# A single load of the second batch's x, mask casts among the first moments, and final sums on TensorE and VectorE

### What is the reference?

```python
def layer_norm(x, gamma):
    return (x - mean(x)) / sqrt(var(x) + EPS) * gamma

# attention and graph, per sequence, HEADS, DHEAD = 16, 64
xn = layer_norm(x, gamma_in)
q, k, v = heads(xn @ Wq) * scale, heads(xn @ Wk), heads(xn @ Wv)
attn = softmax(where(causal_mask, mask_value, q @ k.T))
out = attn @ v
adj = clip(attn + eye(n), 0.0, 1.0)
deg = sum(adj, axis=-1, keepdims=True)
feats = v
for l in range(GNN_DEPTH):                       # 2
    h = adj @ (feats @ gnn_w[l] + gnn_b[l]) / deg
    feats = gelu(h + feats)
out = out + feats @ lin_w + lin_b
attn_out = layer_norm(merge_heads(out) @ Wo, gamma_out)

# experts, DIM, HID, E, TOP_K = 128, 352, 8, 2
def ffn(x):
    probs = softmax(rmsnorm(x) @ router_weight.T)
    topk_w, topk_idx = top_k(probs, TOP_K)       # weights brought to a sum of 1
    moe_out = sum over the token's two experts of
              weight * ((silu(gate) * up) @ down_weight[e].T)
    return x + alpha * moe_out

x = x + attn_out(layernorm(x))
x = x + ffn(layernorm(x))
```

### What was edited?

The load of x for batches 1 to 15 is split: batch 1 gets a load and a semaphore of its own, issued behind the large weights, and the others stay in the old place; VectorE waits for the first in batch 0 and for the second in batch 1. The casts of `pick` and `mask` go in two halves between the steps of the first norm, where they used to stand after `x_low`. Rows of `pairs` are numbered with the partition outermost, so that a partition's part of a chunk lies in one piece of 4 KB. The final sums leave GpSimd: VectorE adds chunks 0, 1 and 2 in the last three rounds of the expert loop, and chunk 6 and half of chunk 7 behind it; TensorE adds chunks 3, 4 and 5 and the other half of chunk 7 as products with the identity, summed in PSUM and copied by ScalarE.

```diff
             sp.dma_start(wvt[:, :, :], wvT.rearrange("(g p) d -> p g d", p=P)).then_inc(w_fold, 16)
+            sp.dma_start(x_all[:, TILES:2 * TILES, :], xv[:, TILES:2 * TILES, :]).then_inc(w_x1, 16)
             sp.wait_ge(k_pads, 1)
...
-            sp.dma_start(x_all[:, TILES:, :], xv[:, TILES:, :]).then_inc(w_x, 16)
+            sp.dma_start(x_all[:, 2 * TILES:, :], xv[:, 2 * TILES:, :]).then_inc(w_x, 16)
...
-            pv = pairs[0:ROWS, :].rearrange("(t p c) d -> p t c d", p=P, c=CHOICES)
+            pv = pairs[0:ROWS, :].rearrange("(p t c) d -> p t c d", p=P, c=CHOICES)
...
             all_rows(DONE)
             for k in range(CHUNKS_DONE):
                 fetch(k)
-            for k in range(2):
-                store(k)
+            for n in range(3):
+                store(chunk(BY_DVE[n]), d_sum, n + 1)
+            store(chunk(BY_PE[0]), a_sum, 1)
             all_rows(STEPS)
-            for k in range(CHUNKS_DONE, CHUNKS_OUT):
-                fetch(k)
-            for k in range(2, CHUNKS_OUT):
-                store(k)
+            fetch(FINAL)
+            store(chunk(BY_DVE[3]), d_sum, 4)
+            store(chunk(BY_PE[1]), a_sum, 2)
+            store(chunk(BY_PE[2]), a_sum, 3)
+            store(FINAL_DVE, d_sum, 5)
+            store(FINAL_PE, a_sum, 4)
...
-                nc.gpsimd.iota(ids[:, :, :], pattern=[[P * CHOICES, BATCHES * TILES], [1, CHOICES]], base=0,
-                               channel_multiplier=CHOICES)
+                nc.gpsimd.iota(ids[:, :, :], pattern=[[CHOICES, BATCHES * TILES], [1, CHOICES]], base=0,
+                               channel_multiplier=BATCHES * TILES * CHOICES)
...
-            d_st.wait(pool, last, 11)
-            for n, k in enumerate(BY_POOL):
-                total(k, n)
...
+            def total(t, k, n):            # TensorE
+                pe.wait_ge(w_got[k], 16)
+                if n >= 4:
+                    pe.wait_ge(a_sum, n - 3)
+                o = bank[n % 4][:, 0:(t.stop - t.start) * DIM]
+                product(o, ident[:, :], got[:, t, 0, :], True, False)
+                product(o, ident[:, :], got[:, t, 1, :], False, False)
+                product(o, ident[:, :], x_all[:, t, :], False, True).then_inc(s_sum, 1)
+
+            for n, k in enumerate(BY_PE):
+                total(chunk(k), k, n)
+            total(FINAL_PE, FINAL, len(BY_PE))
...
+            def total(t, n):               # ScalarE
+                act.wait_ge(s_sum, n + 1)
+                copy(x_all[:, t, :], bank[n % 4][:, 0:(t.stop - t.start) * DIM].rearrange(
+                    "p (t d) -> p t d", d=DIM)).then_inc(a_sum, 1)
...
                 if before is None:
                     small_weights()
+                    dve.wait_ge(w_x1, 16)
+                if before is not None and routed is None:
                     dve.wait_ge(w_x, 16)
...
                     routed(j)
+                    if j in AMONG_STEPS:
+                        n = AMONG_STEPS[j]
+                        total(chunk(BY_DVE[n]), BY_DVE[n], n)
 
             dve.wait_ge(w_x0, 16)
-            for i in range(5):
-                norm_step(0, i)
+            norm_step(0, 0)
+            norm_step(0, 1)
+            mask_casts(0)
+            norm_step(0, 2)
+            norm_step(0, 3)
+            norm_step(0, 4)
+            mask_casts(1)
             low_weights(0)
             norm_step(0, 5)
             low_weights(1)
             dve.wait_ge(w_gin, 16)
             x_low(0)
-            mask_casts()
             before_cast()
...
             sorted_stage()
-            for n, k in enumerate(k for k in range(CHUNKS_OUT) if k not in BY_POOL):
-                total(k, n)
+            total(chunk(BY_DVE[3]), BY_DVE[3], 3)
+            total(FINAL_DVE, FINAL, len(BY_DVE))
```

More of the change, by code:

```diff
@@ L237, in build_program @@
         got = sb("got", [P, BATCHES * TILES, CHOICES, DIM])
-        w_x0, w_x, w_small, w_fold = sem("w_x0"), sem("w_x"), sem("w_small"), sem("w_fold")
+        w_x0, w_x1, w_x, w_small, w_fold = sem("w_x0"), sem("w_x1"), sem("w_x"), sem("w_small"), sem("w_fold")
         w_gin, w_raw = sem("w_gin"), [sem(f"w_raw{i}") for i in range(3)]
@@ L292, in build_program @@
         w_got = [sem(f"w_got{i}") for i in range(CHUNKS_OUT)]
-        d_sum, p_sum, d_part, p_part = sem("d_sum"), sem("p_sum"), sem("d_part"), sem("p_part")
+        d_sum, d_part, s_sum, a_sum = sem("d_sum"), sem("d_part"), sem("s_sum"), sem("a_sum")
         s_tz, a_zh, d_zlo = Signal(sem("s_tz"), 1), Signal(sem("a_zh"), 1), Signal(sem("d_zlo"), 1)
@@ L335, in used_before, with chunk @@
             return (j - slot + RING - 1) // RING
-        BY_POOL = (4, 5)
+        BY_PE, BY_DVE, FINAL = (3, 4, 5), (0, 1, 2, 6), CHUNKS_OUT - 1
+        AMONG_STEPS = {STEPS - 1: 0, STEPS: 1, STEPS + 1: 2}
+        FINAL_PE = slice(FINAL * CHUNK, FINAL * CHUNK + CHUNK // 2)
+        FINAL_DVE = slice(FINAL * CHUNK + CHUNK // 2, CHUNKS_OUT * CHUNK)
+        def chunk(k):
+            return slice(k * CHUNK, (k + 1) * CHUNK)
         block = ctx.enter_context(nc.Block())
@@ L402, in fetch, with store @@
                 sp.dma_start(got[:, t, :, :], pv[:, t, :, :]).then_inc(w_got[k], 16)
[L404 to L409, removed]
+            def store(t, by, n):
+                sp.wait_ge(by, n)
                 sp.dma_start(ov[:, t, :], x_all[:, t, :]).then_inc(w_out, 16)
@@ L438, in _ @@
                 fetch(k)
-            for k in range(2):
-                store(k)
+            for n in range(3):
+                store(chunk(BY_DVE[n]), d_sum, n + 1)
+            store(chunk(BY_PE[0]), a_sum, 1)
             all_rows(STEPS)
-            for k in range(CHUNKS_DONE, CHUNKS_OUT):
-                fetch(k)
-            for k in range(2, CHUNKS_OUT):
-                store(k)
-            sp.wait_ge(w_out, 16 * CHUNKS_OUT)
+            fetch(FINAL)
[4 more added lines that the diff above has]
+            store(FINAL_PE, a_sum, 4)
+            sp.wait_ge(w_out, 16 * (len(BY_PE) + len(BY_DVE) + 2))
         @block.gpsimd
@@ L546, in rows_out @@
                     zout[:, j % RING, :], None, bounds_check=ROWS - 1, oob_is_err=False).then_inc(w_row[j % RING], 16)
[L548 to L554, removed]
             def gate_up_low(b):
@@ L1349, in _ @@
             sorted_stage()
+            def total(t, n):
+                act.wait_ge(s_sum, n + 1)
+                copy(x_all[:, t, :], bank[n % 4][:, 0:(t.stop - t.start) * DIM].rearrange(
+                    "p (t d) -> p t d", d=DIM)).then_inc(a_sum, 1)
+            for n, k in enumerate(BY_PE):
+                total(chunk(k), n)
+            total(FINAL_PE, len(BY_PE))
         @block.vector
@@ L1359, in low_weights, with mask_casts @@
                                        ALU.mult, ALU.subtract).then_inc(k_low, 1)
-            def mask_casts():
+            def mask_casts(a):
                 dve.wait_ge(k_ident, 1)
[L1363 to L1371, removed]
+                rows = slice(a * DHEAD, (a + 1) * DHEAD)
+                V.tensor_copy(pick[rows, 0, 0:DHEAD], ident[rows, rows])
+                V.tensor_copy(pick[rows, 1, DHEAD - 1:P - 1], ident[rows, rows])
+                V.tensor_copy(pick[rows, 1, 0:DHEAD - 1],
+                              ident[rows, a * DHEAD:a * DHEAD + 1].to_broadcast([DHEAD, DHEAD - 1]))
+                done = V.tensor_copy(mask[rows, :, :, :],
+                                 maskf[rows, a, :, :].unsqueeze(2).to_broadcast([DHEAD, 2, TILES, DHEAD]))
+                if a == 1:
+                    done.then_inc(k_casts, 1)
             def before_cast():
@@ L1998, in routed, with total @@
                     table_rest(j - 29)
-            def total(k, n):
-                t = slice(k * CHUNK, (k + 1) * CHUNK)
+            def total(t, k, n):
                 dve.wait_ge(w_got[k], 16)
```

### What did one profiled run look like?

How to read it: one execution, slowest core, us unless ns; L and a number is a source line. 1 busy time by engine, 2 the same in 40 slices (tenths; PEclk the granted TensorE clock), 3 DMA queues, 4 the chain that set the end, 5 groups by cost and what they waited for, 6 DMA issues and landing times.

```text
span 1104.8 us, 28275 instructions
## 1 busy us (share of the span) xinstructions
PE 1047.9 (95%) x8576; PEld 852.4 (77%) x8576; DVE 870.1 (79%) x3624; ACT 781.6 (71%) x2176; POOL 510.2 (46%) x658
## 2 busy tenths in 40 slices
PE   4899999999999999999999999999999999999993
PEld 3777777777777777777777777878787777999993
DVE  4767888797979797979797979797979697767546
ACT  3758686868687878777778786868777776666651
POOL 4424335363636363626272727272626261656444
PEclk9899999999999999999999999999999999999997
DMA  6990000000000000000000000000000012222227
GB/s 182 406 315 1 1 10 11 8 10 8 10 8 10 8 10 8 10 8 10 8 10 8 10 8 10 8 10 8 10 8 10 1 38 73 66 64 74 59 66 232
DMA packets 51813, 50.04 MB, mean 45 GB/s; under 512 B 20569, under 2 KB 43099, under 8 KB 51760
## 3 DMA queue, kind: packets, MB, share of 16 engines
q1 hardware_dynamic: 47440, 40.91, 12.2%
q0 software_dynamic: 4320, 8.47, 2.3%
HBM read 21.23 MB, written 28.58 MB: 45 GB/s over the span
## 4 chain that ended last, share of the span: by engine, by line
PE 61%; DVE 28%; issue 5%; ACT 2%; DMA 2%; SPq 2%; DVEq 0%; POOLq 0%
PE bank L653 50%; DVE eb L1461 6%; DVE nmax L1446 6%; DVE ea L1458 3%; PE bank L796 2%; PE bank L1028 2%; DVE dT L1475 1%; PE bank L757 1%; DVE aT L1480 1%; PE bank L770 1%; PE bank L771 1%; PE bank L773 1%; ACT f1T L1178 1%; DVE z L1495 1%; DMA x_all<-in_x 1%
## 5 line engine op out<-in xcount | busy, mean ns | idle before, releaser
L516 POOL TENSOR_TENSOR ea<-ea,wgt 128x256 f32<-128x256 f32 x128 | 78.2, 611 | 317.4 <-DVE wgt L1470 297.8
L1446 DVE TENSOR_REDUCE nmax<-bank 128x1 f32<-128x128 f32 (+1 forms) x512 | 149.3, 346 | 68.5 <-PE bank L653 68.5
L1120 ACT ACTIVATE gt<-bank 128x512 f32<-128x512 f32 (+1 forms) x256 | 111.7, 493 | 39.3 <-PE bank L773 38.5
L1152 ACT ACTIVATE ea<-bank,nmax 128x128 f32<-128x128 f32 x256 | 96.2, 376 | 59.5 <-DVE nmax L1446 36.8
L518 POOL TENSOR_TENSOR eb<-eb,wgt 128x512 f32<-128x512 f32 x128 | 132.7, 1037 | 0.0
L1461 DVE SCALAR_TENSOR_TENSOR eb<-idw,ssum,eb 128x256 f32<-128x256 f32 x256 | 126.1, 530 | 0.0
L1152 ACT ACTIVATE eb<-bank,nmax 128x256 f32<-128x256 f32 x256 | 123.6, 483 | 0.0
L653 PE MATMUL bank<-gt,vnat 128*64 128x256 f32 (+1 forms) x1024 | 111.2, 336 | 11.3 <-ACT gvT L1120 10.5
L653 PE MATMUL bank<-qk 64*128 64x128 f32 (+1 forms) x1024 | 113.3, 341 | 0.0
L653 PEld LDWEIGHTS bank<-gt,vnat 128*64 128x64 f32 x1024 | 68.3, 136 | 56.8 <-issue 35.0
L544 POOL DMA_INDIRECT pairs<-zout,zin x71 | 69.9, 984 | 80.0 <-DVE zout L1964 67.7
(11 more groups left out here) (237 smaller groups left out, 3103.9 us busy)
## 6 DMA issues: line engine op xcount, KB each, us to landing
slots<-gu_lo SPq DMA_DIRECT2D x33, 520.0 KB, 14.9
zin<-slots SPq DMA_DIRECT2D x71, 65.0 KB, 1.8
got<-pairs SPq DMA_DIRECT2D x8, 512.0 KB, 6.8
zin<-in_guT SPq DMA_DIRECT2D x14, 216.0 KB, 2.9
raw_gu<-in_guT SPq DMA_DIRECT2D x8, 352.0 KB, 3.4
out<-x_all SPq DMA_DIRECT2D x8, 256.0 KB, 2.7
pairs<-zout,zin POOLq DMA_INDIRECT x71
dn<-in_downT SPq DMA_DIRECT2D x2, 512.0 KB, 15.8
```

The source lines that it names most:

```text
L516: nc.gpsimd.tensor_tensor(ea[:, s], ea[:, s], wgt[:, s, 0:2].unsqueeze(2).to_broadcast([P, 2, P]), ALU.mult)
L1120: return nc.scalar.activation(o, i, ACT.Copy, **more)
L1152: done = nc.scalar.activation(e[:, s, a, :], score_bank(n, a)[:, TILE_SCORES[t]], ACT.Exp, bias=nmax[:, s, i:i + 1], accum_out=ssum[:, s, ...
L1446: done = V.tensor_reduce(nmax[:, n % 3, i:i + 1], score_bank(n, a)[:, TILE_SCORES[t]], X, ALU.max, negate=True)
```

### How fast was the old version?

| What | Value |
|---|---|
| time, median of 3 runs | 1107.71 us (1106.59 to 1108.69) |
| profiled execution: time, span | 1106.61 us, 1104.8 us |
| busy PE, DVE, ACT, POOL | 95%, 79%, 71%, 46% of the span |
| granted TensorE clock, mean | 0.99 |
| `x_all<-in_x`, batches 1 to 15: issued, time to landing | 18.66 us, 9.7 us |
| VectorE idle for it in batch 0 | 7.64 us |
| last matmul of the experts ends | 1088.2 us |
| `got<-pairs`, 512 KB: time to landing (shortest, median, longest of 8) | 4.0, 6.8, 10.3 us |
| `out<-x_all`, 256 KB: time to landing (shortest, median, longest of 8) | 2.3, 2.7, 3.5 us |

### What happened to the run time?

Run time went down by 1.0%.

The changed kernel takes 1097.59 us (median of four runs: 1095.42, 1097.30, 1097.87 and 1324.41) against 1108.2 us before (median of four runs). The ratio is 0.9898, with a 95% interval of 0.9876 to 0.9921: about 1% faster, and 0.3 us from the forecast 1097.9 us. The run of 1324.41 us, whose TensorE clock was granted at only 0.752, is left out of the ratio; the median of the other three is 1097.30.

The account below looks back on a forecast made before the run. The long middle was taken as bound by TensorE and left alone; only the first 31 us and last 16 counted. 1107.7 - 7.0 (start) - 2.8 (end) = 1097.9 us, range 1094.5 to 1101.5.

Parts of the forecast that it names:

- About 7 us of waiting come off at the start, and they last: Start: batch 1's x lands long before VectorE needs it; of its 7.64 us wait about 7 go, lasting to the end.
- the small weights: Start: the wait left for VectorE, ended at 20.63 us before; one more issue in the queue may move it 0.5 to 0.9 us.
- The mask casts count for nothing: Start: the casts fill VectorE's idle time before GpSimd's powers; they held TensorE up 0.2 us at most, so nothing is counted.
- The end gains 2.8 us: End: last store goes out near 1098.3 against 1101.1 us, with the same 2.7 us landing, so 2.8 us less.
- the last fetch would leave 0.9 us earlier: End: fetch, behind a store waiting for a sum, leaves near 1092.5 instead of 1093.36 and lands about 4 us later, at 1096.5.
- The copy of the last half: End, behind the last fetch's landing: the last half takes 1.2 us of products and 0.5 us of copy.
- a chunk on TensorE: End: each of TensorE's three chunks costs three products of 512 columns, about 2.3 us, all done by 1096.
- The way to be slower: Expert steps: scattered `pairs` writes lengthen the scatter 2 us or more at eight ring turns, 16 us, about 1114; slower 0.03.

### Why was the prediction right, and which terms were off?

**What made the kernel faster.** The main cause is that VectorE no longer waits for one large load of x in the first batch (7.64 us idle before). With the split of that load as the only edit, the kernel took 1099.36 us against 1108.81 (ratio 0.9912, interval 0.9893 to 0.9931); the whole change, at 1097.59 us, has 0.9898. Batch 1 then starts at 76.52 us instead of 85.01, 8.5 us earlier, and the whole change starts it at 76.41. The second cause is the end: with the new final sums and the new numbering of `pairs`, but the old start, the kernel took 1104.81 us (ratio 0.9973, interval 0.9958 to 0.9987), and the stretch from the last expert result to the end went from 16.2 to 12.9 us.

**About 7 us of waiting come off at the start, and they last.** This step was right. The moments of batch 1 started 7.14 us earlier, and what then held VectorE was the small weights, ready at 21.10 us, 0.47 later than before (0.5 to 0.9 was forecast). From batch 1 to batch 15 both kernels take the same time to within 0.05 us, so nothing later takes the gain back there.

**What that term left out: the clock behind the wait.** TensorE did nothing from 23.4 to 31.0 us before the change, and its granted clock was 0.50 (1.2 of 2.4 GHz) from 27.7 to 34.6 us, so its first 3.5 us of work fell under the lowered clock. After the change the clock is 1.00 there, and the stretch up to batch 1 is 1.46 us shorter on top of the 7.14. Over eight runs the time from TensorE's first work behind the wait to batch 1 was 52.4 to 52.5 us with no lowered clock in it, 54.0 to 54.1 with 3.4 to 3.7 us of it, and 54.7 with 4.9 us; no run changed the clock alone. The page "TensorE: Matmul & The Clock Gate" of the Trainium skill (section "What's actually happening") says that the clock follows how busy TensorE has been recently. The traces of the first batch agree: the clock was 0.50 when TensorE resumed after 7.3 to 8.3 us without work (three runs), and 1.00 after 0.5 to 1.4 us (three runs).

**The mask casts count for nothing.** This was right: batch 1 starts only 0.1 us later in the kernel with the load split alone than in the whole change.

**The end gains 2.8 us.** The size was near (3.2 measured), the way to it was not. The step that failed is that the last fetch would leave 0.9 us earlier, and so land earlier. It left 4.36 us after the last expert result instead of 4.74, only 0.4 earlier, and landed 8.69 us after it instead of 8.70: no earlier at all. With the store out of its way, the fetch had to wait for the last scatter to land, and then it took 4.33 us instead of 3.96. From the chain of work that ended last, in the changed kernel (start, length, what):

```profile
1083.28 3.11 DMA pairs<-zout,zin
...
1086.87 4.33 DMA got<-pairs
```

All 3.2 us lie behind the landing. Before, the last chunk landed at 1097.33, and VectorE, still busy with older chunks, began on it 2.3 us later:

```profile
1099.62 0.68 DVE L2003 TENSOR_TENSOR got<-got 128x512 f32<-128x512 f32 x1
```

After, VectorE waits for it. Counted from the last result, the last store goes out 1.7 us earlier (10.73 instead of 12.44 us) and lands in 1.83 us instead of 3.32: it is 128 KB instead of 256, and a last store of 256 KB took 2.28 and 2.36 us in the two runs with every sum on VectorE. The copy of the last half on TensorE and ScalarE was forecast at 1.7 us and took 2.05 (1091.19 to 1093.24), and a chunk on TensorE 2.6 instead of 2.3.

**Why VectorE was behind, which the prediction did not see.** GpSimd added two chunks beside it. Four of VectorE's additions took 1.63 to 2.06 us in those moments and 0.69 otherwise, 4.4 us more in sum. With GpSimd's two sums given to VectorE, and no other edit, the end took 13.36 us, in a single run, where four traces with GpSimd's sums have 16.17 to 16.18: that alone is 2.8 us, where the whole new end brings 3.2. Of the 2.8, 1.8 are the last store issued earlier (10.66 instead of 12.44 us after the last result) and 1.0 its landing in 2.28 instead of 3.32 us. The page "SBUF — State Buffer" of the Trainium skill ("SBUF: two separate sides") says that VectorE and GpSimd share a pair of ports which one of them holds for a whole instruction, also where VectorE has two inputs in SBUF and GpSimd reads SBUF. The additions here are of that kind, and the trace agrees in their durations: 1.63 to 2.06 us for VectorE's beside GpSimd's of 1.28 to 1.60, and 0.69 without them. TensorE's sums are not needed for the gain: with all sums on VectorE, three of them in the last rounds of the loop, the kernel took 1096.15 us, and the end 12.81 us against 12.99. What the sums in the loop and the new numbering add by themselves was not tried.

**The sum was right partly by luck.** The forecast of 9.8 us less is met by 10.6 in the medians. In the profiled executions the span is 9.3 us shorter, and three terms that the forecast did not have come to only 1.0 us in all: 1.46 us gained behind the first wait, where the clock is no longer lowered, 1.61 us lost between batch 15 and the first expert result, and 0.83 lost in the expert steps. The loss in batch 15 is another fall of the clock, to 0.50 from 904.96 to 908.37 us. Here are the stretches from 900 to 910 us of the changed kernel, and then of the kernel with all sums on VectorE, whose batch 15 starts within 0.4 us of it (stretch: length, busy of PE, PEld, DVE, ACT, POOL, granted clock, DMA share, GB/s):

```profile
900.00:905.00 5.00, 3.21 (x33) 2.55 (x33) 5.00 (x12) 1.79 (x4) 3.61 (x6) 1.00 0.36 122
905.00:910.00 5.00, 5.00 (x27) 4.00 (x26) 3.54 (x7) 2.13 (x5) 1.06 (x2) 0.66 0.45 144
```

```profile
900.00:905.00 5.00, 3.22 (x34) 2.64 (x31) 5.00 (x10) 1.98 (x3) 3.62 (x5) 1.00 0.26 87
905.00:910.00 5.00, 5.00 (x44) 3.74 (x42) 4.83 (x14) 2.97 (x9) 0.66 (x2) 1.00 0.45 144
```

TensorE was as idle in both (3.21 and 3.22 of 5 us busy), and in one the clock fell behind it, to 0.66 in the mean of the stretch, and in the other it stayed at 1.00. The run with the load alone shows the same fall (68.37 us from batch 15 to the first expert result), six others do not (66.8 us). The fall does not belong to the new end or to the split as such, since the kernel with all sums on VectorE has both but for TensorE's part and went without it; what decides it stays open.

**The way to be slower did not come.** The new numbering of `pairs` spreads each step's 128 written rows over the table. The way to be slower was that this lengthens the scatter by 2 us or more at each of the eight turns of the ring of buffers, 16 us in all. The scatters whose landing the trace shows took 2.6 us in the median with the new numbering, and 2.3, 2.4 and 2.5 in three runs with the old. The 71 steps took 148.1, 150.1 and 151.1 us in three runs with it, and 148.9 to 149.7 in five without. Nothing like 16 us is there; whether it costs a part of the 0.8 us stays open, and the old numbering under the new end was not tried.

### What carries over to other kernels?

Look for a load whose first user needs a small part of it: here the user paid the time to landing of the whole, 7.6 us of waiting, and the split, issued behind the large weights, made the small weights 0.47 us later. Price such a wait with the clock behind it: here TensorE, idle for 7 to 8 us, resumed at half clock for 3.5 to 5.0 us, and the runs with that were 1.5 to 2.1 us longer up to batch 1. And before a sum is given to GpSimd to relieve VectorE, read the durations of VectorE's own instructions beside it: two chunks taken off it here cost it more time than they saved.

### What did the hardware show that was not expected?

- Beside GpSimd's additions (1.28 to 1.60 us), VectorE's additions of 128x512 f32 took 1.63 to 2.06 us instead of 0.69. At the start, the casts of `pick` and `mask` took up to 2.96 us while GpSimd ran a subtraction and then cleared tiles, and 0.18 to 0.23 us where the change puts them, beside GpSimd's small powers.
- It goes the other way too: GpSimd's instruction that issues the indirect scatter into `pairs` took 1.39 to 1.40 us beside VectorE's final sums, and 0.97 us in the median of the 71.
- The last fetch took 4.22 to 4.34 us to land in the four kernels that issue two or more stores within 1.4 us behind it, and 3.76 to 4.03 us in the four that issue none for 2.6 us. The stores as the cause are not shown: the kernels differ in more than that.
- The granted clock differs from run to run of one kernel, and the time with it. Ten runs with the new end alone fall in two groups: at a mean clock of 0.997 they took 1101.4 to 1104.5 us, at 0.994 or 0.995 they took 1105.2 to 1108.1.
